# Attention and rail-MLP sandwich on 8 cores: last two weight groups taken by token block, finished tiles normalised four at a time

## The edit

The strides of groups 14 and 15 are ordered by block: both groups for the first block, then both for the next. When group 15 has done a block, VectorE takes mean and variance of each of its four tiles (bn_stats); in the next stride ScalarE takes Ln and Exp for all four at once, VectorE makes four biases in one go, ScalarE applies tile by tile and VectorE adds x1. The last stride alone keeps the steps by tile. Each group's weights come in two transfers with a semaphore each, and the matmuls wait for a half when they reach it. A late transpose waits for the first half of a gelu in place of the whole.

```diff
...
 NT = 16
 NG = 16
 
-STR = [(g, tb) for tb in range(4) for g in range(2)] + [(g, tb) for g in range(2, NG) for tb in range(4)]
+
+STR = ([(g, tb) for tb in range(4) for g in range(2)]
+       + [(g, tb) for g in range(2, NG - 2) for tb in range(4)]
+       + [(g, tb) for tb in range(4) for g in range(NG - 2, NG)])
 NSTR = len(STR)
+LAST = NSTR - 1
 NA = 6
...
         rs2 = sb("rs2", (128, 2 * NT), F32)
         rs3 = sb("rs3", (128, 4), F32)
         cm2 = sb("cm2", (128, NT), F32)
+        mvf = sb("mvf", (128, 8), F32)
         smf = sb("smf", (128, 12), F32)
         rsf = sb("rsf", (128, 12), F32)
         kc_run = sb("kc_run", (128, 8), F32)
...
                 n["ra"] += 1
 
             def late_tl(k):
-                t.wait_ge(S["a_ge"], n["ra"])
+
+                t.wait_ge(S["a_g1"], n["ra"])
                 t.wait_ge(S["v_lt"], k + 1)
                 turn(0, lnt[k % 2]).then_inc(S["p_tl"], 1)
                 n["tl"] = k + 1
...
             def c_proj(T):
                 st, tt = T // 4, T % 4
                 grp = STR[st][0]
-                if tt == 0:
-                    t.wait_ge(S["dwc%d" % (grp % 2)], 16 * (grp // 2 + 1))
                 if T >= 2:
                     t.wait_ge(S["v_oa"], T - 1)
                 for cc in range(8):
                     if tt == 0 and cc % 4 == 0:
+                        t.wait_ge(S["dwc%d%d" % (grp % 2, cc // 4)], 16 * (grp // 2 + 1))
                         t.wait_ge(S["a_ge"], 2 * st + cc // 4 + 1)
                     for oh in range(2):
                         c = (T % 2) * 1024 + oh * 512
...
                 v.tensor_tensor(oacc[:, c + h0:c + h1], oacc[:, c + h0:c + h1], x1t[r][:, h0:h1],
                                 op=ALU.add).then_inc(S["v_fin"], 1)
 
+            def last_stats(tile):
+                r = tile % 4
+                v.drain()
+                stats(mvf[:, 2 * r:2 * r + 2], oacc[:, tile * 1024:(tile + 1) * 1024],
+                      tile % 2).then_inc(S["v_sf"], 1)
+
+            def last_bias4(tb):
+
+                v.wait_ge(S["a_rf"], tb + 1)
+                v.tensor_tensor(smf[:, 0:4], AP(mvf, 0, [[8, 128], [2, 4]]), rsf[:, 4:8], op=ALU.mult)
+                v.drain()
+                v.scalar_tensor_tensor(rsf[:, 8:12], smf[:, 0:4], -1.0, cm2[:, 4 * tb:4 * tb + 4],
+                                       op0=ALU.mult, op1=ALU.subtract).then_inc(S["v_nmf"], 4)
+
             def last_bias(tile):
 
                 r = tile % 4
-                v.wait_ge(S["a_rf"], tile + 1)
+                v.wait_ge(S["a_rf"], 3 + r + 1)
                 v.scalar_tensor_tensor(rsf[:, 8 + r:9 + r], smf[:, 4 + r:5 + r], rsf[:, 4 + r:5 + r],
                                        cm2[:, tile:tile + 1], op0=ALU.mult,
                                        op1=ALU.subtract).then_inc(S["v_nmf"], 1)
...
                 tile = 4 * tb + T % 4
                 acc = oacc[:, tile * 1024:(tile + 1) * 1024]
                 part = psB[:, (T % 2) * 1024:(T % 2) * 1024 + 1024]
-                if grp == NG - 1:
+                if T // 4 == LAST:
 
                     r = tile % 4
-                    if tile >= 1:
+                    if r:
                         last_bias(tile - 1)
                     v.wait_ge(S["p_cp"], T + 1)
                     v.scalar_tensor_tensor(acc, acc, 1.0, part, op0=ALU.mult, op1=ALU.add,
...
                     v.drain()
                     v.tensor_scalar(smf[:, 4 + r:5 + r], smf[:, r:r + 1], -1.0 / DM, None,
                                     op0=ALU.mult).then_inc(S["v_sm"], 1)
-                    if tile >= 1:
-                        add_x1(tile - 1, 0, 1024)
+                    add_x1(tile - 1, 0, 1024)
                     continue
                 v.wait_ge(S["p_cp"], T + 1)
                 if grp == 0:
...
                     v.tensor_copy(acc, part).then_inc(S["v_oa"], 1)
                 else:
                     v.tensor_tensor(acc, acc, part, op=ALU.add).then_inc(S["v_oa"], 1)
+                if grp == NG - 1:
+                    last_stats(tile)
+                    if T % 4 == 0 and tb:
+                        add_x1(tile - 1, 0, 1024)
+                if grp == NG - 2 and tb:
+
+                    if T % 4 == 0:
+                        last_bias4(tb - 1)
+                    else:
+                        add_x1(tile - 5, 0, 1024)
 
                 k = NA + 2 + 2 * (T // 4)
                 if T % 4 == 0 and NA + 2 < k <= NT:
...
                 a.wait_ge(S["p_ra"], k + 1)
                 if st >= 3:
                     a.wait_ge(S["p_cp"], 4 * (st - 2))
-                a.activation(hb[st % 3][:, b * 2048:b * 2048 + 1024], psZ[:, 0:1024], AF.Gelu)
+                a.activation(hb[st % 3][:, b * 2048:b * 2048 + 1024], psZ[:, 0:1024], AF.Gelu).then_inc(S["a_g1"], 1)
                 a.activation(hb[st % 3][:, b * 2048 + 1024:(b + 1) * 2048], psZ[:, 1024:2048],
                              AF.Gelu).then_inc(S["a_ge"], 1)
 
...
             gelu(0)
             gelu(1)
 
+            def last_rstd4(tb):
+                a.wait_ge(S["v_sf"], 4 * tb + 4)
+                a.activation(rsf[:, 0:4], AP(mvf, 1, [[8, 128], [2, 4]]), AF.Ln, bias=EPS)
+                a.drain()
+                a.activation(rsf[:, 4:8], rsf[:, 0:4], AF.Exp, scale=-0.5).then_inc(S["a_rf"], 1)
+
             def last_rstd(tile):
 
                 r = tile % 4
-                a.wait_ge(S["v_sm"], tile + 1)
+                a.wait_ge(S["v_sm"], r + 1)
                 a.activation(lnt[tile % 2][:, :], oacc[:, tile * 1024:(tile + 1) * 1024], AF.Square,
                              bias=smf[:, 4 + r:5 + r], accum_out=smf[:, 8 + r:9 + r])
                 a.drain()
...
                     tl(NA + T // 2)
                 if T % 4 == 3 and NA + 2 + T // 2 < NT:
                     rstd3_two(NA + 2 + 2 * (T // 4))
-                if T >= NSTR * 4 - NT:
-                    tile = T % 16
-                    if tile >= 1:
+                grp, tb = STR[T // 4]
+                if grp == NG - 2 and tb:
+
+                    if T % 4 == 0:
+                        last_rstd4(tb - 1)
+                    last_apply(4 * tb - 4 + T % 4, 0, 1024)
+                if T // 4 == LAST:
+                    tile = 4 * tb + T % 4
+                    if T % 4:
                         last_apply(tile - 1, 0, 1024)
                     last_rstd(tile)
             last_apply(NT - 1, 0, 512)
...
                         ).then_inc(S["dwo"], 16)
 
             def wc_load(grp):
-                g.dma_start(AP(wcb[grp % 2], 0, [[8 * 1024, 128], [1024, 8], [1, 1024]]),
-                            AP(wcT, grp * 1024 * 1024, [[1024, 128], [128 * 1024, 8], [1, 1024]])
-                            ).then_inc(S["dwc%d" % (grp % 2)], 16)
+                for h in range(2):
+                    g.dma_start(AP(wcb[grp % 2], h * 4096, [[8 * 1024, 128], [1024, 4], [1, 1024]]),
+                                AP(wcT, (2 * grp + h) * 512 * 1024,
+                                   [[1024, 128], [128 * 1024, 4], [1, 1024]])
+                                ).then_inc(S["dwc%d%d" % (grp % 2, h)], 16)
 
             def tile_in(k):
                 r = k % 2
```

More of the change, by code:

```diff
@@ L36 @@
     "dxl0", "dxl1", "dao0", "dao1", "dai0", "dai1", "dxt0", "dxt1", "dx10", "dx11", "dl3",
-    "dwc0", "dwc1", "dlt", "dxr0", "dxr1", "dxr2", "dxr3", "dout",
+    "dwc00", "dwc01", "dwc10", "dwc11", "dlt", "dxr0", "dxr1", "dxr2", "dxr3", "dout",
     "v_sv", "a_sv", "v_ini", "a_hi", "v_lo", "v_cst", "v_st1", "a_rs1", "v_lnx", "p_tx", "v_tx", "a_tx",
@@ L42 @@
     "p_tc", "v_tc", "p_o", "a_o", "v_sh", "v_s2", "a_r2", "v_x1", "v_s3", "a_r3", "v_lt",
-    "p_tl", "a_tl", "p_rb", "v_rb", "p_ra", "a_ge", "p_cp", "v_oa", "v_sm", "a_rf", "v_nmf",
+    "p_tl", "a_tl", "p_rb", "v_rb", "p_ra", "a_g1", "a_ge", "p_cp", "v_oa", "v_sf", "v_sm", "a_rf", "v_nmf",
     "a_ap", "v_fin",
```

## The computation

```python
x = L0_attn_x                                   # (4, 4096, 1024) float32
x = x + layernorm(attention(layernorm(x)))      # random-feature linear attention, 16 heads of 64
x = x + layernorm(ffn(layernorm(x)))            # eps 1e-5, mean and variance over 1024

def ffn(x):                                     # 4 heads, 64 rails of width 16
    y = einsum('btri,hrij->bthrj', x.reshape(b, t, 64, 16), rail_maker)
    z = einsum('bthrj,hrkj->bthrk', y, rail_up_proj)       # 16 -> 64 in each rail
    h = gelu(z.reshape(b, t, 16384), approximate=False)
    return h @ w_cproj.T                        # w_cproj (1024, 16384)
```

## Baseline

| what | value |
|---|---|
| time, median of 3 runs | 1570.17 us (1568.95 to 1571.95) |
| profiled execution: its time, and the span of its slowest core | 1571.37 us, 1569.8 us |
| spans of the 8 cores | 1559.3 to 1569.8 us |
| TensorE busy over the span | 1462.8 us (93%) |
| VectorE, ScalarE busy | 742.9 us (47%), 708.3 us (45%) |
| chain that ended last, share of the projection's matmuls | 51% |
| granted TensorE clock, mean of the slowest core | 0.979 |

### Profiler output for the unedited kernel

The page is one execution under the profiler, slowest core; times in us unless marked ns, Lnnn a source line. Parts: engine busy times, 40 slices in busy tenths (PEclk is TensorE's granted clock), DMA queues, the critical chain, the costliest instruction groups (busy, mean ns, idle before and its releaser), DMA issues.

```text
span 1569.8 us, 26613 instructions; the slowest of 8 cores (1559.3 to 1569.8 us)
## 1 busy us (share of the span) xinstructions
PE 1462.8 (93%) x9724; PEld 747.6 (48%) x9864; DVE 742.9 (47%) x1164; ACT 708.3 (45%) x1104; POOL 53.6 (3%) x87
## 2 busy tenths in 40 slices
PE   4999989999999859999999999999999999999976
PEld 3566656566566524443444444444444444444432
DVE  4466546777777756633333333333333333333355
ACT  2677776677777634532222222222222222222397
POOL 2000000000000001100000000000000000000000
PEclk8999999999999979999999999999999999999998
DMA  9911101231222743505123123123113113113055
GB/s 183 174 56 56 55 28 68 96 102 64 80 102 70 139 177 121 194 20 96 16 39 54 16 39 54 16 39 54 21 34 54 23 32 54 24 30 54 0 177 198
DMA packets 46318, 114.23 MB, mean 73 GB/s; under 512 B 3921, under 2 KB 8145, under 8 KB 46161
## 3 DMA queue, kind: packets, MB, share of 16 engines
q0 software_dynamic: 31184, 69.51, 21.7%
q1 hardware_dynamic: 15010, 43.02, 8.3%
HBM read 129.59 MB, written 26.21 MB: 99 GB/s over the span
## 4 chain that ended last, share of the span: by engine, by line
PE 79%; ACT 6%; issue 4%; DVE 3%; DMA 2%; ACTq 2%; DVEq 1%; POOL 0%; POOLq 0%
PE psB L819 51%; PE psP L356 10%; PE psP L398 6%; PE psP L537 3%; PE psZ L793 2%; PE psPt L328 2%; DMA wk_bf<-wqkvT 1%; PE psP L402 1%; PE psF L424 1%; DMA wc<-wcT 1%; ACT lnt L1563 1%; DVE oacc L1235 1%; ACTq L1565 1%; PE psS L475 1%; PE psP L541 1%
## 5 line engine op out<-in xcount | busy, mean ns | idle before, releaser
L819 PE MATMUL psB<-wc,h 128*128 128x512 bf16 x4003 | 909.7, 382 | 24.3 <-DVE oacc L1235 14.4
L819 PEld LDWEIGHTS psB<-wc,h 128*128 128x128 bf16 x4096 | 392.2, 98 | 505.6 <-issue 61.8
L1250 DVE TENSOR_TENSOR oacc<-oacc,psB 128x1024 f32<-128x1024 f32 x224 | 273.5, 1221 | 538.8 <-PE psB L819 538.8
L1414 ACT ACTIVATE h<-psZ 128x1024 bf16<-128x1024 f32 x128 | 131.1, 1024 | 621.4 <-PE psZ L793 621.3
L356 PE MATMUL psP<-xT,wk_bf 128*128 128x256 bf16 x1024 | 131.0, 281 | 11.0 <-DMA wk_bf<-wqkvT 6.9
L398 PE MATMUL psP<-wv_bf,xT 128*128 128x512 bf16 x487 | 127.2, 386 | 4.1 <-ACT va L1361 1.6
L1415 ACT ACTIVATE h<-psZ 128x1024 bf16<-128x1024 f32 x128 | 130.2, 1017 | 0.0
L356 PEld LDWEIGHTS psP<-xT,wk_bf 128*128 128x128 bf16 x1024 | 99.8, 101 | 29.3 <-issue 15.5
L1284 ACT ACTIVATE zK<-psP,bqkv_sb 128x256 bf16<-128x256 f32 x128 | 53.4, 470 | 42.6 <-PE psP L356 42.3
L537 PE MATMUL psP<-wout_bf,ctxT 128*128 128x512 bf16 x234 | 61.8, 386 | 8.2 <-ACT zQ L1284 4.5
L356 PE MATMUL psP<-xT,wq_bf 128*128 128x256 bf16 x512 | 63.1, 272 | 4.4 <-DVE ctx L969 1.7
(11 more groups left out here) (139 smaller groups left out, 1124.0 us busy)
## 6 DMA issues: line engine op xcount, KB each, us to landing
wc<-wcT POOLq DMA_DIRECT2D x16, 2048.0 KB, 15.3
xl<-x_carry SPq DMA_DIRECT2D x16, 512.0 KB, 5.1
xl<-x_own SPq DMA_DIRECT2D x16, 512.0 KB, 4.1
ao_dr<-ao SPq DMA_DIRECT2D x32, 256.0 KB, 2.1
ai<-ao_dr POOLq DMA_DIRECT2D x16, 512.0 KB, 4.7
xt<-x_own POOLq DMA_DIRECT2D x16, 512.0 KB, 4.1
x_dr<-xt POOLq DMA_DIRECT2D x16, 512.0 KB, 3.0
y_out<-oacc SPq DMA_DIRECT2D x15, 512.0 KB, 2.9
```

The source lines that it names most:

```text
L819: m = t.matmul(psB[:, c:c + 512], hb[st % 3][:, cc * 512 + tt * 128:cc * 512 + tt * 128 + 128], wcb[grp % 2][:, cc * 1024 + oh * 512:cc * ...
L1250: v.tensor_tensor(acc, acc, part, op=ALU.add).then_inc(S["v_oa"], 1)
L1414: a.activation(hb[st % 3][:, b * 2048:b * 2048 + 1024], psZ[:, 0:1024], AF.Gelu)
```

## Expected

TensorE was taken as the bound, 7.34 us per two tiles; 19 us from the strides, about 3 from halves, some 1 from transposes, perhaps 1 back, together 22 to 23, gave 1547.5 us, from 1543.5 to 1554.

## Timing with the edit

Faster: a run takes 1.5% less time than it did.

The changed kernel takes 1546.49 us (median of 4 runs, 1545.68 to 1548.21) against 1571.06 us before (median of 4): a ratio of 0.9847, 95% interval 0.983 to 0.9864, or 24.6 us less. Medians in this document leave out runs in which the cores of one die ran at a much lower clock.

A forecast was written before the change was run, and what follows sets the result against it.

The forecast's parts named there:

- VectorE takes the next tile only after the earlier one's deviation: Last group before the change: VectorE waits for the earlier tile's reciprocal deviation, and TensorE waits 14.4 us for VectorE.
- the strides alone: Last eight strides: TensorE goes through at its pace, first tile end 1485.48 to near 1540; end near 1550.5, 19 us less.
- The end: After TensorE's last tile: the chain by tile lags some 2 us, and 8.6 us follow the last tile's add.
- The weights in halves and the transposes: First load's 2.5 us wait mostly goes, with about 3 us of slow clock; earlier transposes take some 1 of 1.7 us.
- The counter-term: Group 15's weights have one stride of cover, as the load of the earlier wait had; perhaps 1 us comes back.
- The way to the other side: Three finishing strides: ScalarE's order stalls TensorE, group 15's weights late; at 7 us a stride about 1573 us; slower: 0.02.
- the 12 forecast: Stride of group 14: ScalarE has two gelus, four applies and two table loads, about 12 of 14.7 us.

## Review

### Why the prediction was right

The forecast was 1547.5 us, within 1543.5 to 1554; the kernel took 1546.49.

**The main cause.** Before the change, ScalarE had more to do in the last weight group than TensorE's pace allows. For two tiles it had two table loads (1.28 us each), two halves of a gelu, two squares, two applies and the small ones. From one load for Ln to the next this took 10.9 us, of which ScalarE was busy for 10.05, while TensorE needs 7.34 us for the same two tiles:

```profile
1500.01 1.28 ACT L1566 ACT_TABLE_LOAD   x1
...
1505.38 1.28 ACT L1414 ACT_TABLE_LOAD   x1
...
1510.92 1.28 ACT L1566 ACT_TABLE_LOAD   x1
```

VectorE's add waited for ScalarE, and TensorE for VectorE, 14.4 us in all. The waits also cost clock: behind waits of 3.11 and 3.38 us the granted clock was 0.77 in the mean from 1515 to 1530 us, so part of that stretch ran at the lower level of 1.2 GHz, and 31 matmuls took 8.75 us where they take 7.08 at 2.4 GHz:

```profile
1515.00:1530.00 15.00, 12.83 (x47) 4.95 (x47) 7.73 (x15) 13.68 (x21) 0.00 (x0) 0.77 0.59 184
```

```profile
1514.29 8.75 PE L819 MATMUL psB<-wc,h 128*128 128x512 bf16 x31 [3.38 <-DVE oacc L1235]
```

TensorE's last matmul ends 27.2 us earlier in the changed kernel (1533.7 against 1560.9 us). Waits of 17.5 us that are gone make up most of it, 14.4 of them for VectorE and the others for the weights and the transposes; the rest, nearly 10 us, fits the 10.6 us by which TensorE's busy time fell, the clock after the weights' wait included.

That it is ScalarE's occupancy is shown by two kernels in the old order with each tile finished as it comes, compared with the kernel before with only the weights in halves and the earlier transposes (1564.8 us). With Ln and Exp replaced by Identity, so that no table changes, it took 1552.5 us, 12.3 us less, two tiles took ScalarE 8.46 us, and the wait fell from 14.1 to 4.1 us. With VectorE's next add put before the earlier tile's bias, it took 1566.4 us, nothing less: the wait only moved along VectorE's stream, and ScalarE still took 10.66 us for two tiles. The reading "VectorE takes the next tile only after the earlier one's deviation" was true of the trace, but it was not what set the pace.

The 12.3 us are the price of all 11 table loads of the old finishing. The change takes out only 4 of them (5.1 us of ScalarE); it takes more off ScalarE by leaving 12 of the 16 squares to VectorE's statistics (13.8 us). The prediction spoke of the loads, and of the squares only as statistics that VectorE has room for. How much of the gain comes from the fewer loads and how much from the squares, no run separates.

The Trainium skill (ScalarE: Activation LUTs, What ACT_TABLE_LOAD costs) gives 1283 ns for a load and adds some 1380 ns of drain, 2.66 us for a switch. The traces agree on the load, 1283 ns, but show no such drain here: the load starts 0.05 us after the instruction before it, and Ln 0.01 us behind the load. Its rule to batch activations by table set (section Table sets: the hidden batching unit) is what this change does for the four tiles of a block, with 7 loads left of 11.

**What the batch and the order do together.** Right as forecast: in the changed kernel TensorE's batches of rails matmuls, one for every two tiles, stay 7.34 us apart to the end, with no wait for VectorE. For the strides alone the forecast was 1569.8 - 1550.5 = 19.3 us, with TensorE at its pace through fifteen tiles and six batches of rails (the words say five, the sum rightly counts six); by the medians it was 18.3 us. Neither half suffices. The order by block with each tile finished as it comes took 1563.4 us, 1.4 us less than halves and transposes alone and within the noise, with 10.1 us of waits. The batch of four in the old order took 1556.2 us, 8.6 us less: TensorE was hardly held any more (1.8 us), but the last stride had eight tiles to finish, VectorE was busy for 14.27 of 15 us, reloads of x1 took 7 and 11 us, and the end came 18.8 us after TensorE's last matmul. Both together took 1546.5 us, 18.3 us less. The order gives the finished tiles a stride more of room for VectorE and for the transfers; which of these weighs more in the last 9.7 us, the runs do not separate.

**The end.** Right: some 2 us between TensorE's end and the last add, and 8.6 us behind that add, were forecast; measured were 1.8 and 8.6 us, 10.4 us from TensorE's last matmul to the end.

**The weights in halves and the transposes.** Right in mechanism, too small in size: about 4 us were forecast, 3 for the load and 1 for the transposes. On the old order the two together gave 6.5 us, and whole loads put back into the changed kernel cost 6.0 us, there with two waits on the slowest core, 2.5 us for group 2's weights and 1.5 us for group 15's. The term was read from one core, whereas the wait differs from core to core: 0.7 to 2.5 us in the profile before, 0.8 to 3.0 us with whole loads put back. (On some cores the trace names VectorE's add for it, but the load landed 0.3 to 0.4 us before TensorE went on, and the add that the program needs there had long been done.) The time is that of the slowest core, and before the change the two cores that waited 2.5 us, the one that set the time among them, also had a granted clock of 0.89 between 715 and 730 us, so partly at 1.2 GHz, where the others had 1.00. What part of the 6.5 us belongs to the transposes was not tried alone; TensorE's waits for them were 1.7 us before and 1.1 us in the changed kernel.

**The counter-term.** About 1 us was set aside for group 15's weights, whose load has one stride (one group with one block of 512 tokens) of cover. No core of the changed kernel waited for them; with whole loads six cores did, for 0.3 to 2.1 us. So the gain was 18.3 + 6.5 = 24.8 us by the parts, 24.6 measured, where 22 to 23 were forecast: 2.5 us more from halves and transposes, 1 us that did not come back, 1 us less from the strides. That the time itself came within 1.0 us of the forecast is in part luck: the kernel before, forecast from 1570.17 us, was at 1571.06 us beside the changed one.

**The way to the other side** (7 us lost in each finishing stride) did not come: in a stride of group 14, 14.7 us long, ScalarE was busy for 8.5 us, less than the 12 forecast, because two of the four applies fall beyond the stride's end; a stride of group 15, for which gelus alone were forecast, had 6.9 us with them.

### What to carry to other kernels

Where an engine finishes tiles beside its regular work, add up its time per tile, table loads included, against the pace of the engine that should set the time; here 10.9 against 7.34 us made the wait, and the releaser that the trace names (VectorE) was only the messenger. Batch the functions that change tables, move reductions to an engine with time to spare, and give the batch a stride of room on every engine and queue that it touches: half of the gain was lost when the batch had to share VectorE and the DMA engines with the last group's own strides. A wait that one core shows as 2.5 us and another as 0.7 is worth its price on the slowest core, clock included, not the average; and where a wait names an engine, compare the landing time of the transfer that the same instruction needs.

### What was not expected

In the old order with the batch of four, reloads of 512 KB of x1 among the stores of the result took 7.04 and 11.00 us on the chain, with the DMA engines busy for 0.85 of the time from 1515 us to the end, against a median of 5.5 us in the changed kernel, where they were busy for 0.63 from 1515 us on: the finishing stage was held there by what followed TensorE, although TensorE itself waited for 1.8 us only. And two transfers of half a load, issued one behind the other, let TensorE start earlier: with both halves in flight between 700 and 715 us the slowest core waited 1.2 us (old order) or not at all (changed kernel) and kept its clock, where the whole load had cost 2.5 us of wait and then a granted clock of 0.89.
